# A decoder layer on one core: a new order of work in the first attention, its start on more banks and two queues, and the last normalisation moved into the experts' block

## The edit

- **Start.** Weights are loaded and split into high and low parts in thirds, the first third ahead of the rest. The constants' loads go from ScalarE's queue to SyncE's. The five projections of sequences 0 and 1 use five PSUM banks. Of sequence 0, q is moved by SyncE and k by ScalarE, and its maxima by ScalarE.
- **Loop.** The pieces of a step stand in another order on TensorE, with the order on ScalarE and VectorE to match. The fourth unit of `weigh` is put off into the next step; the sixteen maxima are placed within the first six pairs of scores; the output projection and the second projection of the sequence ahead stand one pair later, the values' projection after the second `weigh`.
- **Borders.** Two of the zero writes are made early in the second attention, the eight others half by SyncE and half by ScalarE. `finish` is gone: its loads, statistics, scaling and stores follow the tiles inside the experts' block. The inverse root is an `add` and a `pow` on GpSimd in place of ScalarE's `Ln` and `Exp` with a Newton step on VectorE; GpSimd computes the shift too. The last tile's down-projection runs token half by token half.

```diff
+        def third(a, b):
+            return by_k(a)[:, :, b * C:(b + 1) * C]
+
+
+        early = {(0, 0): a_bank, (0, 1): m0, (0, 2): m1, (1, 0): st_bank[0], (1, 1): st_bank[1]}
+
+        def own_bank(st, b):
+
+            return early.get((st.low, b), a_bank) if st.low == st.high else a_bank
+
+        def move_part(eng, st, half, i):
+
+            hs = slice(half * H // HALVES, (half + 1) * H // HALVES)
+            eng.wait_ge(own_ready, st.s * 2 + (i + 1))
+            row = 0
+            for lo, hi in PLANES["qk"[i]]:
+                for l in range(lo, hi):
+                    eng.dma_start((qs, ks)[i][row:row + D, st.par, hs, 0:N], own[:, st.par, i, l, half * N:(half + 1) * N]
+                                  ).then_inc(qk_loaded[st.par][half], 16)
+                    row += D
+
+        def load_maxima(eng, st):
+
+            eng.wait_ge(nm_drained, st.s + 1)
+            eng.dma_start(qs[ROWS:ROWS + 3, st.par], nmT[:, st.par]).then_inc(nm_loaded[st.par], 16)
...
-            for s in range(2):
-                load_x(batch(s))
+            load_x(batch(0))
+            sp.dma_start(by_k(w_raw[0])[:, :, C:], wqkv[:, :, C:]).then_inc(w_loaded[1], 16)
+            load_x(batch(1))
+            sp.dma_start(const[:], hbm["const"]).then_inc(kept_loaded, 16)
+            sp.dma_start(by_k(w_raw[1]), hbm["wx"].rearrange("(k p) n -> p k n", p=P)).then_inc(w_loaded[2], 16)
             for s in range(2):
                 load_resid(batch(s))
                 load_c(batch(s))
+            for name in ("wp1", "wp2"):
+                sp.dma_start(kept[name][:], hbm[name]).then_inc(kept_loaded, 16)
+            for name in ("bp1", "bp2"):
+                for t in range(TT):
+                    sp.dma_start(kept[name][:, t], hbm[name].to_broadcast([P, C])).then_inc(kept_loaded, 16)
+            sp.dma_start(kept["rw"][:], hbm["rw"].rearrange("(k p) e -> p k e", p=P)).then_inc(kept_loaded, 16)
+            for t in range(TT):
+                sp.dma_start(kept["rb"][:, t], hbm["rb"].to_broadcast([P, NE])).then_inc(kept_loaded, 16)
+            for half in range(HALVES):
+                move_part(sp, batch(0), half, 0)
             load_x(batch(2))
             sp.wait_ge(ks_set, 1)
-            for s in range(2):
-                for half in range(HALVES):
-                    move(batch(s), half)
-                if s == 0:
-                    load_x(batch(3))
-            load_maxima(batch(0))
+            for half in range(HALVES):
+                move(batch(1), half)
+            load_x(batch(3))
...
             def own_features(st, b):
 
                 if b == 0:
-                    if st.high < 1:
-                        pe.wait_ge(w_split, 1)
                     pe.wait_ge(x_split, st.s + 1)
-                    if st.low == st.high == 1:
-                        pe.wait_ge(v_drained, 1)
-                    if st.since(2):
+                if st.high < 1:
+                    pe.wait_ge(w_split, b + 1)
+                if st.since(2):
+                    if b == 0:
                         pe.wait_ge(nm_drained, st.s - 1)
-                else:
-                    pe.wait_ge(own_res_ready, st.s * 2 + 1)
-                features(a_bank, w1, b, xp[st.par]).then_inc(own_filled, 1)
+                    else:
+                        pe.wait_ge(own_res_ready, st.s * 2 + 1)
+                features(own_bank(st, b), w1, b, xp[st.par]).then_inc(own_filled, 1)
...
-                def then(piece, *args):
-
-
-                    piece(*args)
-                    more_maxima()
-
-                def weigh_between(st, g):
-
+                def pair_of_scores(pair, more):
+
+                    for e in range(2):
+                        scores(st, 2 * pair + e)
+                        for _ in range(more[e]):
+                            more_maxima()
+
+                def weigh_unit(st, g):
                     for c in range(TT):
                         weigh(st, g, c)
-                        more_maxima()
-
-                for pair in range(H // 2):
-                    if pair == 6 and st.before(B - 1):
-                        turn_maxima(nxt)
-                    then(scores, st, 2 * pair)
-                    then(scores, st, 2 * pair + 1)
-                    if pair == 0:
-                        for t in range(TT):
-                            for a in range(PAIRS):
-                                tail(project, st, t, a)
-                        ahead(own_features, st, 2, 0)
-                    if pair == 1:
-                        ahead(own_features, st, 2, 1)
-                    if pair == 2:
-                        weigh_between(st, 0)
-                    if pair == 3:
-                        ahead(own_values, st, 1)
-                    if pair == 4:
-                        then(tail, turn_x, st)
-                        weigh_between(st, 1)
-                        then(tail, project_q, st)
-                    if pair == 5:
-                        tail(project_k, st)
-                    if pair == 6:
-                        for c in range(TT):
-                            weigh(st, 2, c)
+
+                pair_of_scores(0, (1, 1))
+                tail(weigh_unit, st, UNITS - 1)
+                ahead(own_features, st, 2, 0)
+                pair_of_scores(1, (1, 2))
+                for t in range(TT):
+                    for a in range(PAIRS):
+                        tail(project, st, t, a)
+                pair_of_scores(2, (1, 2))
+                ahead(own_features, st, 2, 1)
+                pair_of_scores(3, (1, 2))
+                weigh_unit(st, 0)
+                pair_of_scores(4, (1, 2))
+                pair_of_scores(5, (1, 1))
+                tail(turn_x, st)
+                weigh_unit(st, 1)
+                ahead(own_values, st, 1)
+                tail(project_q, st)
+                pair_of_scores(6, (0, 0))
+                if st.before(B - 1):
+                    turn_maxima(nxt)
+                tail(project_k, st)
+                weigh_unit(st, 2)
+                pair_of_scores(7, (0, 0))
                 tail(project_v, st)
-                for c in range(TT):
-                    weigh(st, 3, c)
 
             steps(pe, step, back=4)
             last = batch(B - 1)
+            for c in range(TT):
+                weigh(last, UNITS - 1, c)
...
-            weights_high(0)
-            for s in range(2):
-                x_part(batch(s))
-            for b in range(2):
-                own_part(batch(0), b)
+            own_weights_high(0)
+            x_part(batch(0))
+            for b in (1, 2):
+                own_weights_high(b)
+            own_part(batch(0), 0)
+            x_part(batch(1))
+            own_part(batch(0), 1)
             drain_values(batch(0))
             for b in range(2):
                 own_part(batch(1), b)
+            act.wait_ge(ks_set, 1)
+            for half in range(HALVES):
+                move_part(act, batch(0), half, 1)
+            drain_maxima(batch(0))
+            load_maxima(act, batch(0))
             x_part(batch(2))
-            weights_high(1)
-            drain_maxima(batch(0))
+            cross_weights_high()
 
             def step(st):
                 for pair in range(H // 2):
-                    if pair in (1, 2):
-                        ahead(own_part, st, 2, pair - 1)
-                    if pair == 4:
-                        ahead(drain_values, st, 1)
-                        ahead(x_part, st, 3)
-                    if pair == 6:
+                    if pair == 1:
+                        ahead(own_part, st, 2, 0)
+                    if pair == 3:
+                        ahead(own_part, st, 2, 1)
+                    if pair == 7:
                         ahead(drain_maxima, st, 1)
                         tail(high_k, st)
                     probabilities(st, pair)
-                    if pair == 1:
+                    if pair == 2:
                         tail(spread, st)
-                    if pair == 3:
+                    if pair == 4:
                         tail(norm, st)
-                    if pair == 4:
+                    if pair == 5:
                         tail(high_x, st)
+                        ahead(drain_values, st, 1)
                         tail(high_q, st)
-                    if pair == 7:
-                        tail(drain_v, st)
+                        ahead(x_part, st, 3)
+                tail(drain_v, st)
...
-            weights_low(0)
-            for s in range(2):
-                x_rest(batch(s))
+            own_weights_low(0)
+            x_rest(batch(0))
+            for b in (1, 2):
+                own_weights_low(b)
             own_rest(batch(0), 0)
+            x_rest(batch(1))
             own_rest(batch(0), 1)
             own_rest(batch(1), 0)
             own_rest(batch(1), 1)
@@ -850,24 +877,24 @@
             for i in range(2 * TT):
```

(240 more changed lines are left out.)

6 lines of the change are left out of this document (3 added, 3 removed).

## The computation

```python
# x [16,256,256], context [16,77,512]; 16 heads of 16 channels
q, k, v = split(x @ Wqkv)                        # first attention
a = softmax(where(|i-j| <= 8, q @ k.T * SCALE, -1e9))
x = layernorm(x + (a @ v) @ Wproj + bproj)
q, k, v = split(x @ w_qkv.T)                     # second attention
k, v = concat(context_k, k), concat(context_v, v)
x = layernorm(x + (softmax(q * scale @ k.T) @ v) @ w_proj.T + b_proj)
gates, topi = softmax(top_2(x @ router_w.T + router_b))
y = sum over e of gate_e * ((silu(x @ gate_w[e].T) * (x @ up_w[e].T)) @ down_w[e].T)
x = layernorm(x + y)
```

## Where the time went without the edit

| what | us |
|---|---|
| median of three runs | 1633.51 |
| the profiled execution's own time | 1635.12 |
| its span in the profile | 1633.3 |
| TensorE busy, 0 to 20 / 20 to 45 / 45 to 75 | 5.83 / 15.93 / 19.70 |
| TensorE, VectorE, ScalarE busy, 100 to 360 | 242.62, 176.44, 115.77 |
| TensorE busy, 850 to 880 / 880 to 910 | 22.85 / 5.17 |
| TensorE busy, 940 to 1590 | 647.20 |
| TensorE busy, 1590 to 1633 | 0.41 |

### Its profile

One profiled execution on the slowest core, in us unless ns is written; L12 is line 12 of the kernel. 1 busy time (PEld: TensorE's weight loads), 2 busy tenths in 40 slices (PEclk: granted clock), 3 DMA queues, 4 the chain that ended last, 5 costly groups with the idle time before them and its releaser, 6 DMA issues. The chain is left out here.

```text
span 1633.3 us, 40115 instructions
## 1 busy us (share of the span) xinstructions
PE 1446.7 (89%) x12956; PEld 1218.9 (75%) x12956; DVE 1087.6 (67%) x2511; ACT 830.2 (51%) x1599; POOL 930.7 (57%) x1170
## 2 busy tenths in 40 slices
PE   4699999999859899999894799999999999999990
PEld 3577777777625555555553799999999999999990
DVE  3476776666558788788884666766756756657654
ACT  2244444444416566566563555555555555555545
POOL 4234434444210323323334689899899899889980
PEclk9999999999969999899997799999999999999995
DMA  6255665655733554354433565675665765665645
GB/s 170 68 132 135 148 156 125 160 138 129 189 82 101 179 151 145 101 143 139 117 105 110 187 225 196 217 232 181 225 225 184 243 204 194 243 193 180 202 107 212
DMA packets 193577, 268.30 MB, mean 164 GB/s; under 512 B 36112, under 2 KB 164320, under 8 KB 178528
## 3 DMA queue, kind: packets, MB, share of 16 engines
q1 hardware_dynamic: 177360, 246.23, 48.7%
q0 software_dynamic: 14304, 18.75, 5.6%
q10 hardware_dynamic: 1840, 2.41, 0.6%
HBM read 188.70 MB, written 52.65 MB: 148 GB/s over the span
## 5 line engine op out<-in xcount | busy, mean ns | idle before, releaser
L1399 DVE TENSOR_REDUCE c_nm<-c_sm 128x1 f32<-128x333 f32 x512 | 236.1, 488 | 32.6 <-PE c_sm L1143 30.1
L1927 POOL TENSOR_TENSOR e_wd<-wd_raw,e_wd 128x512 fp32r<-128x512 f32 x156 | 241.9, 1550 | 12.7
L1872 DVE TENSOR_TENSOR e_h<-e_u,e_silu 128x512 f32<-128x512 f32 x156 | 106.2, 681 | 207.5 <-PE e_u L1782 207.4
L1852 DVE TENSOR_TENSOR gu_lo<-gu_raw,gu_hi 128x1024 fp32r<-128x1024 f32 x156 | 195.8, 1256 | 32.3 <-ACT gu_hi L1810 32.2
L1810 ACT CAST gu_hi<-gu_raw 128x1024 fp32r<-128x1024 f32 x156 | 163.5, 1049 | 79.5 <-PE e_u L1782 55.0
L1329 ACT ACTIVATE c_pm<-c_st 128x512 f32<-128x512 f32 x256 | 138.7, 594 | 103.1 <-PE c_st L1156 102.8
L1143 PE MATMUL c_sm<-ks,qs 96*128 96x333 bf16 x512 | 162.9, 330 | 28.5 <-DVE c_nm L1399 10.9
L1913 POOL DMA_INDIRECT scratch_sum<-e_y,e_home x78 | 157.0, 2012 | 41.2 <-issue 25.7
L1795 PE MATMUL e_y<-e_wd,e_h_hi 128*128 128x256 f32 x624 | 178.9, 287 | 0.2 <-POOL e_wd L1927 0.2
L1780 PE MATMUL e_g<-e_x_hi,gu_hi 128*128 128x256 f32 x624 | 175.1, 281 | 4.0 <-DVE e_h L1872 2.6
L1797 PE MATMUL e_y<-e_wd,e_h_lo 128*128 128x256 f32 x624 | 176.3, 283 | 0.0
(11 more groups left out here) (208 smaller groups left out, 4097.7 us busy)
## 6 DMA issues: line engine op xcount, KB each, us to landing
gu_raw<-in_wg SPq DMA_DIRECT2D x39, 1024.0 KB, 6.4
gu_raw<-in_wu SPq DMA_DIRECT2D x39, 1024.0 KB, 9.1
wd_raw<-in_wd SPq DMA_DIRECT2D x39, 1024.0 KB, 4.7
qs<-b_own SPq DMA_DIRECT2D x192, 64.0 KB, 2.4
ks<-b_own SPq DMA_DIRECT2D x192, 64.0 KB, 2.8
e_xs<-scratch_xs SPq DMA_DIRECT2D x39, 260.0 KB, 8.1
scratch_q<-b_planes SPq DMA_DIRECT2D x16, 384.0 KB, 2.9
scratch_k<-b_planes SPq DMA_DIRECT2D x16, 384.0 KB, 4.9
```

The lines of the kernel that those rows point to most:

```text
L1399: nc.vector.reduce_max(nm[:, st.par, n // TT, n % TT:n % TT + 1], sm_bank[n % sms][:, 0:NK], AX.X, negate=True).then_inc(sm_drained, 1)
L1852: nc.vector.tensor_tensor(gu_lo[:, :, :, cut], gu_raw[:, st.par, :, :, cut], gu_hi[:, :, :, cut], ALU.subtract).then_inc(gu_split, 1)
L1927: nc.gpsimd.tensor_tensor(wd[:, st.par, cut, 1], wd_raw[:, cut], wd[:, st.par, cut, 0], ALU.subtract).then_inc(wd_split, 1)
```

## Timing with the edit

Run time stayed within half a per cent, down by 0.34%.

The changed kernel takes 1627.55 us (median of 20 runs, 1622.15 to 1637.53) against 1633.91 us before (20 runs): ratio 0.9966, 95% interval 0.9951 to 0.9981. That is faster by 0.3%, where 1.2% was forecast.

What follows compares the result with a forecast made beforehand. TensorE was taken to set the pace of the first attention's loop and of the experts; 1633.5 - 14 (start) + 4 (loop) - 10 (borders) = 1613 us, range 1598 to 1630.

Steps and rivals of the forecast that it cites:

- Start: Before the first score: sooner projections, fewer handovers, moves in two queues and maxima not queued behind sequence 1's moves, 14 us off.
- Loop: First attention's loop: waits for the residue (1.1 us) and project_q (0.24) covered, new stalls against them, 4 us worse in all.
- Borders: The two later borders and the last stage: 2.5, 3.5 and 4.5 us off, together taken as 10 us.
- zero writes: Border before the experts: eight writes taking 9.15 us in one queue, halved over two queues, 2.5 us off.
- new stalls of TensorE replace the old ones: Loop: maxima three to a pair on a crowded VectorE cost 0 to 0.5 us more per step, 4 us in all.
- the five projections would start sooner: Start: projections some 5 us sooner, and five banks remove the four handovers of about 1.5 us each between them.
- issue set the first maximum: Start: with two queues, maxima begin after 12 issues in a row instead of 24; first maximum near 23 us.
- these writes ended last: Border before the experts: once halved, the zero writes end before the last scatters, 2.5 us off.
- End: From the last add's issue to the kernel's end: 3.5 us off for a block border, 4.5 for cheaper final rounds.
- the border that is gone: Between the last add's issue and the loads: a block border taken as half of 6.65 us, 3.5 us off.
- the shorter rounds: Last stage: a final round costs ScalarE's 2.07 us rather than 2.63, 4.5 us off.

## Review

### Why the prediction was right in some parts and wrong in the sum

**The main cause: the loop's new order costs about two thirds of what start and end give.** The forecast was 1613 us, a gain of 20; the kernel takes 1627.55, a gain of 6. With the loop's old order put back and all else left as changed, the kernel took 1615.47 us, 0.9887 of the kernel before; the whole change stands at 0.9966. The difference, 0.0079 of 1635, is 13 us. The new order alone, put into the old kernel, made it slower: 1650.48 us, ratio 1.0159 (1.0074 to 1.0245). In the profiles the stretch from the first score to the second attention grew by 16.5 us where the forecast had 4 for the loop. That is 12.5 us too little; the start fell short by 3, the zero writes by 3.3, and the stretches hardly touched gave 2.9 back.

**Loop, the term that was mis-sized.** The forecast named the mechanism: maxima three to a pair, just where VectorE also has the residual sum and the refinement, so that new stalls of TensorE replace the old ones. It priced them at 0 to 0.5 us a step and 4 us in all. Measured, TensorE's two large waits a step for the residue and for `project_q`, 13.7 us in the ten steps from 100 to 360 us, gave way to 20.3 us of waits for VectorE's reductions, and a step went from 25.30 to 25.86 us: some 8 us in fifteen steps, twice the term. One wait of 1.13 us lies behind the output projection. There VectorE does sum and statistics, 1.4 us, before it reads the maximum whose bank TensorE needs; with that sum three maxima later, under a projection, the wait was gone, a step fell to 24.8 to 25.2 us and the kernel to 1612.17 us, 0.9846 (0.9807 to 0.9885) of before. The other, 0.9 us, lies in the fifth pair of scores, where VectorE has a transposition, a piece of the refinement and a reciprocal between two maxima (289.91 to 290.91 us in the changed kernel); no run moved these, so their part in it is not shown.

**Loop, what the forecast did not have.** In the new order the clock granted to TensorE drops to 1.2 GHz for a few microseconds now and then. In the changed kernel three steps with such a stretch took 27.3, 27.4 and 26.8 us, together some 4 us more than three steps without; with one queue at the start a single such step took 29.0. All four profiled executions with that order, the one with the sum put later among them, show it between 100 and 430 us; the two with the old order show a granted clock of 1.00 from 100 to 420 us. The drop at 211 us in the changed kernel follows 3 us in which TensorE was busy for 2.10. The Trainium skill, page TensorE: Matmul & The Clock Gate, section "Part 1: The HAM clock gate", says that the slow level is the default and that activity releases it; this drop fits that, with 0.81 and 0.62 granted in the two windows of 3 us behind that one. But most steps have the same wait of 0.9 us and no drop. Which wait of a step brings a drop about, and why only some steps have one, is open.

**Start: 14 us forecast, 11 measured** (first score at 54.31, then 43.33 us). That the five projections would start sooner and run without most of the handovers was right: they are under way from 5.58 us, where 12.70 was the start before, and one wait of 0.46 us stands where there were three of 1.40 and one of 0.77. The step that failed is that issue set the first maximum, with 12 issues in a row to come instead of 24. It had two things wrong. Before, the first maximum needed only the first half of the heads, which is 12 moves, and these were issued by 27.03 us, 8.8 ahead of the maximum:

```profile
19.00 3.93 SPq L296 DMA_DIRECT2D qs<-b_own  x6
23.28 3.75 SPq L296 DMA_DIRECT2D ks<-b_own  x6
```

What it waited for last was VectorE's copies of the constants (its own row names `iota`, after 3.57 us of idling); they stand behind the last projection's residue (32.91 us) in VectorE's order:

```profile
34.42 1.34 DVE L851 COPY iota<-consts 128x8 f32<-128x8 f32 x4
```

After, the copies were done by 22 us and the maximum waited for the landing of k. With both queues sending, a move took 7.5 to 8.1 us to land, and the first maximum came at 27.84 us, not near 23. With all moves back in one queue they landed in 2.7 to 2.8 us, the first maximum came at 24.11 and the first score at 41.95. So the second queue gave nothing here, though that run also changed the order of the moves. From 20 to 40 us the share of the DMA engines was 1.12 to 1.29 with two queues and 0.38 to 0.84 with one. The Trainium skill, page DMA: Bandwidth & Descriptors, section "Queues, rings and completion order", says that the queues of SyncE and ScalarE each have a ring on the same 16 DMA engines and no engines of their own; the landing times fit that.

**Zero writes: 2.5 us forecast, none found.** From the last scatter's issue to the experts' first load it was 9.04 us before, 9.80 with two queues and 9.41 with the eight writes back in one. The step that failed is that these writes ended last. With two queues they were issued by 894.1 us and had landed some 3.5 us after the last scatter's issue, instead of 5.1 before; SyncE then waited 5.9 us at the block border instead of 3.6. What fills these last microseconds was not settled.

**End: 8 us forecast, 8.5 measured, right.** From the last add's issue to the first load of the sums it was 8.20 us before and 3.58 after, 4.6 less for the border that is gone (3.5 forecast). From that load to the end it was 31.1 and 27.2, 3.9 less for the shorter rounds (4.5 forecast). With the zero writes the forecast's terms for the borders add up to 10.5, which it took as 10.

**The rest.** The second attention and the experts, hardly touched, took 418.9 to 424.3 us and 683.2 to 692.5 us in six profiled executions. The spread in the experts does not follow the loop's order: the old kernel had 690.0 us with the old order, and 683.2 and 683.7 were those with the old order put back and with the sum put later. So the totals of these two may owe some of their gain to it, and the stretch from the first score to the second attention is the surer measure of the loop: 416.5 and 417.9 us with the old order, 429.6 to 434.8 with the new one, 421.4 with the sum put later.

### What to carry to other kernels

When pieces are reordered on engines that work in order, write down for the engine that serves the bottleneck what lies between two of its answers; a long piece belongs where the bottleneck has work of its own that needs no answer (here 1.4 us of sum and statistics under a projection: 25.9 to 25.0 us a step). A wait that is taken away counts only with the wait that comes in its place, and another order can cost clock as well (here some 4 us of the loop's 16.5). Before a second queue is counted on, read what the waiting engine was released by (here copies on VectorE, not the moves), and compare the time to landing with one queue and with two.

### What the runs showed of the hardware that was not expected

- **A power on GpSimd took four to five times as long as an add or a multiplication of the same shape** (1.05 us against 0.21 to 0.25). One round of the last stage on GpSimd:

```profile
1606.77 0.25 POOL L2015 TENSOR_SCALAR e_rstd<-e_mv 128x4 f32<-128x4 f32 x1 [5.59 <-DVE e_mv L1952]
1607.10 1.05 POOL L2016 TENSOR_TENSOR e_rstd<-e_rstd,e_power 128x4 f32<-128x4 f32 x1
1608.23 0.21 POOL L2017 TENSOR_TENSOR e_shift<-e_mv,e_rstd 128x4 f32<-128x4 f32 x1
1608.54 0.25 POOL L2018 TENSOR_SCALAR e_shift<-e_shift 128x4 f32<-128x4 f32 x1
1608.86 0.23 POOL L2015 TENSOR_SCALAR e_rstd<-e_mv 128x4 f32<-128x4 f32 x1
```

  A round takes GpSimd 2.09 us here (1606.77 to 1608.86), as long as ScalarE's four scalings (16.28 us in eight rounds, 2.03 each). ScalarE's four scalings took 2.07 us before as well, so GpSimd's round costs nothing that shows yet; it leaves no room for a shorter scaling.
- **The experts' last tiles have two paces.** With the same tile loop, the six tiles behind the 31st (of 39, from a tile's second add to the next tile's) took 18.2 to 19.2 us each in four profiled executions and 17.1 to 17.4 in the two others, 8 to 10 us in all. The granted clock was 1.00 from 1480 to 1540 us in all six, so it is not the clock there. What decides it is open.
